# The store of y moved behind the edge rows in SyncE's order, and x, xT, y and the added rows laid out in DRAM as one 2 KB run per partition

## The edit

The block that stores y stands at the end of SyncE's step, behind the loads for stages 2 and 3 and the two transfers of the edge rows, in place of before them. In DRAM, x and out are laid out as (sample, partition, s, column) and xT as (sample, partition, k, column), so that each partition reads or writes 2 KB in one run; the host transposes. The rows that GpSimd adds are stored twice in a row in DRAM, 512 numbers each, and each partition reads one run of 2 KB.

```diff
@@ SyncE, load_x
-                sp.dma_start(x_sb[at.buf][:], x[bass.ds(at.n, 1)].rearrange("o (s p) h -> p (o s) h", p=P)
+                sp.dma_start(x_sb[at.buf][:], x[bass.ds(at.n, 1)].rearrange("o p s h -> (o p) s h")
                              ).then_inc(x_loaded[at.buf], 16)
                 sp.dma_start(rows0_sb[at.buf][:],
-                             rows0[bass.ds(e, 1), 1:3].rearrange("o r h -> (o r) h").partition_broadcast(P)
+                             rows0[bass.ds(e, 1)].rearrange("o r h -> (o r) h").partition_broadcast(P)
                              ).then_inc(x_loaded[at.buf], 16)
@@ SyncE, step
-                        sp.dma_start(xT_sb[:], xT[bass.ds(at.n, 1)].rearrange("o (k p) s -> p (o k) s", p=P)
+                        sp.dma_start(xT_sb[:], xT[bass.ds(at.n, 1)].rearrange("o p k s -> (o p) k s")
                                      ).then_inc(wi_loaded, 16)
...
-                at = At(j, odd, 6)
-                if at.on:
-                    if is_last(at):
-                        for s in range(ST):
-                            sp.wait_ge(ln_step[3], LN_STEPS[3] * at.n + LN_RESID + 2 * (s + 1))
-                            sp.dma_start(out[at.n, s * P:(s + 1) * P], y[at.buf][:, s]).then_inc(y_stored[at.buf], 16)
-                    else:
-                        sp.wait_ge(y_beta_added[at.buf], 16 * (at.use + 1))
-                        passed()
-                        sp.dma_start(out[bass.ds(at.n, 1)].rearrange("o (s p) h -> p (o s) h", p=P), y[at.buf][:]
-                                     ).then_inc(y_stored[at.buf], 16)
                 at = At(j, odd, 2)
...
                     sp.dma_start(p_minus[P - 1:P, 0, :], edges[0:1, 0, :]).then_inc(edges_swapped, 16)
                     sp.dma_start(p_plus[0:1, 1, :], edges[P - 1:P, 1, :]).then_inc(edges_swapped, 16)
+                at = At(j, odd, 6)
+                if at.on:
+                    if is_last(at):
+                        for s in range(ST):
+                            sp.wait_ge(ln_step[3], LN_STEPS[3] * at.n + LN_RESID + 2 * (s + 1))
+                            sp.dma_start(out[at.n, :, s], y[at.buf][:, s]).then_inc(y_stored[at.buf], 16)
+                    else:
+                        sp.wait_ge(y_beta_added[at.buf], 16 * (at.use + 1))
+                        passed()
+                        sp.dma_start(out[bass.ds(at.n, 1)].rearrange("o p s h -> (o p) s h"), y[at.buf][:]
+                                     ).then_inc(y_stored[at.buf], 16)
@@ GpSimd
-                nc.gpsimd.dma_start(target[:], row.partition_broadcast(P).unsqueeze(1).to_broadcast([P, ST, H]),
+                nc.gpsimd.dma_start(target[:].rearrange("p s h -> p (s h)"), row.partition_broadcast(P),
                                     accum_op=ALU.add).then_inc(signal, 16)
...
-                add_row(x_sb[at.buf], rows0[bass.ds(e, 1), 0].rearrange("o h -> (o h)"), x_bias_added[at.buf])
+                add_row(x_sb[at.buf], bias0[bass.ds(e, 1)].rearrange("o h -> (o h)"), x_bias_added[at.buf])
...
-                add_row(y[at.buf], rows[B3_ROW], y_beta_added[at.buf])
+                add_row(y[at.buf], beta3, y_beta_added[at.buf])
@@ host
+        "x": a["x"].reshape(B, ST, P, H).transpose(0, 2, 1, 3),
+        "xT": a["x"].transpose(0, 2, 1).reshape(B, KT, P, S).transpose(0, 2, 1, 3),
+    "bias0": np.tile(l0["bo"], (1, ST)), "beta3": np.tile(l3["ln_beta"], ST)
```

More of the change, by code:

```diff
@@ L99, in stencil_constants, with program @@
     return np.ascontiguousarray(np.stack(tiles, 1)), np.ascontiguousarray(np.broadcast_to(ends, (P, 16)))
-def program(nc, x, xT, indices, dt, wi, wo, rows0, grids, w2, w2_sr, b2a, b2b, rows2, rows, cols2, w3, emb,
+def program(nc, x, xT, indices, dt, wi, wo, rows0, bias0, grids, w2, w2_sr, b2a, b2b, bias2, rows, beta3, cols2, w3, emb,
             down, down_b, up, consts, ends, out):
@@ L278, in _ @@
             sp.dma_start(index_in[:], indices).then_inc(index_loaded, 16)
-            sp.dma_start(xT_sb[:], xT[0].rearrange("(k p) s -> p k s", p=P)).then_inc(wi_ahead, 16)
+            sp.dma_start(xT_sb[:], xT[0]).then_inc(wi_ahead, 16)
             sp.sem_inc(y_stored[0], 16)
@@ L467, in add_layer2_bias @@
                 pool.sem_inc(pool_passed, 1)
-                add_row(x2[at.buf], rows2[bass.ds(c, 1)].rearrange("o h -> (o h)"), x2_bias_added[at.buf])
+                add_row(x2[at.buf], bias2[bass.ds(c, 1)].rearrange("o h -> (o h)"), x2_bias_added[at.buf])
             def add_layer3_beta(at):
@@ L1265 @@
     b2b = np.stack([v.reshape(KT, P).T for v in (l2["b1_nr"], l2["b1_tsr"], l2["b2_sr"], none_h)])
-    rows2 = np.stack([l2["b2_nr"], l2["b2_tsr"], l2["b3_sr"], none_h])
+    bias2 = np.tile(np.stack([l2["b2_nr"], l2["b2_tsr"], l2["b3_sr"], none_h]), (1, ST))
     w3, emb = np.zeros((E3 + 1, P, P + 1), f32), np.zeros((E3, P, 1), f32)
@@ L1275 @@
     arrays = {
-        "x": a["x"], "xT": a["x"].transpose(0, 2, 1),
+        "x": a["x"].reshape(B, ST, P, H).transpose(0, 2, 1, 3),
+        "xT": a["x"].transpose(0, 2, 1).reshape(B, KT, P, S).transpose(0, 2, 1, 3),
         "indices": np.concatenate([a["itok_B_0_7"], a["itok_B_0_2"], a["itok_B_0_15"]]).reshape(1, 3 * B),
-        "dt": a["condB_dt"], "wi": wi, "wo": wo, "rows0": np.stack([l0["bo"], l0["gamma"], l0["beta"]], axis=1),
+        "dt": a["condB_dt"], "wi": wi, "wo": wo, "rows0": np.stack([l0["gamma"], l0["beta"]], axis=1), "bias0": np.tile(l0["bo"], (1, ST)),
         "grids": np.concatenate([a["L1_cond_A_grid"], a["L1_cond_B_grid"]]).reshape(5, ST, P, H).transpose(2, 0, 1, 3),
-        "w2": w2, "w2_sr": blocks_of_rows(l2["w2_sr"]), "b2a": l2["b1_sr"].reshape(NA, P).T, "b2b": b2b, "rows2": rows2,
+        "w2": w2, "w2_sr": blocks_of_rows(l2["w2_sr"]), "b2a": l2["b1_sr"].reshape(NA, P).T, "b2b": b2b, "bias2": bias2,
         "rows": np.stack([l2["gamma"], l2["beta"], l3["ln_gamma"], l3["ln_beta"], l3["up_b"]]),
         "cols2": np.stack([l2["gamma"].reshape(KT, P).T, l2["beta"].reshape(KT, P).T], axis=1),
-        "w3": w3, "emb": emb,
+        "beta3": np.tile(l3["ln_beta"], ST), "w3": w3, "emb": emb,
         "down": blocks_of_rows(down), "down_b": down_b, "up": up,
@@ L1291 @@
         args[name] = nc.dram_tensor(f"in_{name}", value.shape, mybir.dt.from_np(value.dtype), kind="ExternalInput").ap()
-    args["out"] = nc.dram_tensor("out", (B, S, H), F32, kind="ExternalOutput").ap()
+    args["out"] = nc.dram_tensor("out", (B, P, ST, H), F32, kind="ExternalOutput").ap()
     program(nc, **args)
-    return run_bass_kernel_spmd(nc, [given], core_ids=[0]).results[0]["out"]
+    result = run_bass_kernel_spmd(nc, [given], core_ids=[0]).results[0]["out"]
+    return result.transpose(0, 2, 1, 3).reshape(B, S, H)
```

## The computation

```python
# stage 0: one of 8 experts, H 256 -> I 1024 -> H 256
h = gelu(einsum('bsh,bhi->bsi', x, Wi[e]) + bi[e])
r = einsum('bsi,bih->bsh', h, Wo[e]) + bo[e] + x
x = layernorm(r) * gamma[e] + beta[e]
# stage 1: finite differences along rows and columns of the 256x256 field
df = -grad(A * f) + grad2(B * f) * 0.5
x  = maximum(f + df * dt, 0)
# stage 2: one of 3 MLPs (or none), then x + out and a layer norm with gamma, beta
# stage 3: adapter 256 -> 64 -> expert 64x64 -> 256
hidden = gelu(x @ down.T + down_b)
hidden = hidden @ expert_W[d].T + expert_b[d] + domain_emb[d]
y = layernorm(hidden @ up.T + up_b + x) * ln_gamma + ln_beta
```

## The kernel as it stood

| what | value |
|---|---|
| median of 3 runs | 419.85 us (418.39 to 420.72) |
| profiled execution, its own time | 418.84 us |
| its span | 417.2 us |
| TensorE busy | 375.9 us, 90% of the span |
| VectorE busy | 336.3 us, 81% |
| ScalarE busy | 247.2 us, 59% |
| GpSimd busy | 151.8 us, 36% |
| DMA moved | 69.07 MB in 43726 packets, of which 35890 are under 2 KB |
| landing of store of y | median 4.3 us, 256 KB |
| landing of x | median 9.5 us, 256 KB |
| landing of the row added to y | median 10.4 us, 256 KB |
| mean granted clock of TensorE | 0.967 |

### Profiler output for the unedited kernel

One profiled execution on the slowest core, in us unless ns is written; L12 is line 12 of the kernel. 1 busy time (PEld: TensorE's weight loads), 2 busy tenths in 40 slices (PEclk: granted clock), 3 DMA queues, 4 the chain that ended last, 5 costly groups with the idle time before them and its releaser, 6 DMA issues.

```text
span 417.2 us, 9006 instructions
## 1 busy us (share of the span) xinstructions
PE 375.9 (90%) x2342; PEld 328.4 (79%) x2343; DVE 336.3 (81%) x752; ACT 247.2 (59%) x601; POOL 151.8 (36%) x224
## 2 busy tenths in 40 slices
PE   7796996999999599979999997999899999997880
PEld 6786975989898498969898886988698988876650
DVE  1359999999679689988998799899984987987463
ACT  1535383647658185956867493959395674646551
POOL 0101161314234251815362353525250623533442
PEclk9898996999999899989999999999999999999996
DMA  6997792848349591949577394939490771713424
GB/s 195 325 341 244 244 298 42 276 62 284 52 153 192 165 245 24 288 103 288 88 240 145 132 233 169 227 102 255 137 267 16 232 152 16 96 25 59 77 30 105
DMA packets 43726, 69.07 MB, mean 166 GB/s; under 512 B 9266, under 2 KB 35890, under 8 KB 39602
## 3 DMA queue, kind: packets, MB, share of 16 engines
q1 hardware_dynamic: 30194, 55.39, 38.9%
q0 software_dynamic: 12784, 12.32, 23.0%
q10 hardware_dynamic: 720, 1.00, 0.7%
HBM read 64.48 MB, written 4.19 MB: 165 GB/s over the span
## 4 chain that ended last, share of the span: by engine, by line
PE 52%; DMA 12%; DVE 8%; issue 6%; SPq 4%; ACT 4%; POOL 2%; DVEq 0%; ACTq 0%; POOLq 0%
PE o_ps L1055 15%; PE h_ps L1027 12%; DMA y<-in_rows 10%; PE l2o_ps L1027 6%; PE l2h_ps L1027 4%; PE l_ps L1165 3%; PE l_ps L1166 3%; PE l2h_ps L1105 2%; PE pair_ps L1069 2%; DMA p_plus<-edges 2%; PE pair_ps L1157 2%; PE pair_ps L1142 2%; ACT r L549 1%; DVE wi_lo L863 1%; DVE y L807 1%
## 5 line engine op out<-in xcount | busy, mean ns | idle before, releaser
L1055 PE MATMUL o_ps<-wo_sb,hT 128*128 128x256 f32 x512 | 118.3, 386 | 3.1 <-ACT hT L580 3.1
L1055 PEld LDWEIGHTS o_ps<-wo_sb,hT 128*128 128x128 f32 x512 | 96.1, 192 | 16.8 <-issue 3.5
L580 ACT ACTIVATE hT<-h_ps,wo_sb 128x256 f32<-128x256 f32 x128 | 51.9, 473 | 86.6 <-PE h_ps L1027 79.2
L1027 PE MATMUL h_ps<-xT_hi,wi_lo 128*128 128x256 f32 x256 | 73.7, 288 | 4.8 <-DVE wi_lo L863 3.2
L1027 PE MATMUL h_ps<-xT_hi,wi_hi 128*128 128x256 f32 x256 | 73.1, 285 | 0.0
L1027 PE MATMUL h_ps<-xT_lo,wi_hi 128*128 128x256 f32 x256 | 73.1, 285 | 0.0
L416 POOL TENSOR_TENSOR rstd<-mv,minus_half 128x2 f32<-128x2 f32 x16 | 11.1, 696 | 118.3 <-DVE mv L791 118.3
L1027 PEld LDWEIGHTS h_ps<-xT_hi,wi_lo 128*128 128x128 f32 x256 | 49.7, 194 | 5.5 <-issue 5.5
L1027 PEld LDWEIGHTS h_ps<-xT_lo,wi_hi 128*128 128x128 f32 x256 | 49.8, 195 | 0.1
L1027 PEld LDWEIGHTS h_ps<-xT_hi,wi_hi 128*128 128x128 f32 x256 | 49.7, 194 | 0.0
L863 DVE TENSOR_TENSOR wi_lo<-wi_sb,wi_hi 128x512 fp32r<-128x512 f32 x64 | 41.1, 684 | 0.3 <-ACT wi_hi L542 0.3
(11 more groups left out here) (135 smaller groups left out, 891.9 us busy)
## 6 DMA issues: line engine op xcount, KB each, us to landing
wo_sb<-in_wo SPq DMA_DIRECT2D x15, 1028.0 KB, 9.2
wi_sb<-in_wi SPq DMA_DIRECT2D x15, 1024.0 KB, 5.2
xT_sb<-in_xT SPq DMA_DIRECT2D x16, 256.0 KB, 2.7
x_sb<-in_x SPq DMA_DIRECT2D x16, 256.0 KB, 9.5
rows_sb<-in_rows SPq DMA_DIRECT2D x16, 256.0 KB, 10.6
x_sb<-in_rows POOLq DMA_DIRECT2D x16, 256.0 KB, 11.7
x<-in_rows POOLq DMA_DIRECT2D x16, 256.0 KB, 7.4
y<-in_rows POOLq DMA_DIRECT2D x15, 256.0 KB, 10.4
```

What stands on the lines that cost most here:

```text
L580: nc.scalar.activation(hT[at.buf][:, it, :], h_ps[:, it % 4, :], ACT.Gelu, bias=wo_sb[at.buf][:, BI + it:BI + it + 1]).then_inc(h_act, 1)
L1027: mm = nc.tensor.matmul(target, lhs, rhs, start=(n == 0), stop=(n == len(passes) - 1))
L1055: mm = nc.tensor.matmul(o_ps[:, s, :], hT[at.buf][:, it, s * P:(s + 1) * P], wo_sb[at.buf][:, it * H:(it + 1) * H], start=(it == 0), stop= ...
```

## Forecast, written ahead of the run

TensorE was taken to bound most of the middle. About 11 us of edge waits less 2.5 for VectorE, with 1 for the layouts, gave about 9.5 us off 419.85: 410.4 us, in 405 to 417.

## Timing with the edit

Change in run time: -4.2%.

The changed kernel takes 401.07 us (median of 4 runs, 400.18 to 401.49) against 419.12 us for the kernel before (4 runs): a ratio of 0.958, with a 95% interval of 0.951 to 0.965.

The account below looks back on a forecast made before the run.

Parts of the forecast that it names:

- The layouts were priced at 0 to 2 us: Loads, stores and added rows: same bytes in longer runs, few waits on the path; 0 to 2 us saved, mostly first steps.
- The edge transfer would go out as soon as the edges are ready: Stencil's edge rows: transfers leave at about 246.8 and land at about 249.1, 4.5 us earlier, covering about 11 us of waits.
- Its price for the order, 11 less 2 to 3 us: Store moved behind the edge rows: about 11 us of TensorE's edge waits saved, less 2 to 3 us of returning pauses.
- What held the edges was the small loads behind the store: SyncE's step: y stored at 246.78, then loads for stages 2 and 3, so the first edge transfer issued only at 251.33.
- VectorE would take back 2 to 3 us: Middle of the kernel: VectorE busy 23.84 of 25 us, so some pauses return before another product, costing 2 to 3 us.
- The rival, that a TensorE without pauses would be granted a lower clock: Four middle windows falling to 0.93, about 1.8 us longer each, 7 us in all; 422 us; slower by over 0.5%: 0.05.

## Afterwards

### Why the prediction was wrong

The main cause of the measured 18.1 us is the doubled rows: with only the rows that GpSimd adds laid out as one 2 KB run per partition, the kernel took 407.33 us against 421.0, 13.7 us less. Moving the store behind the edge rows adds about 6 us to that (ratio 0.953 with both against 0.967). Counted the other way, the move alone gave 9.3 us and the doubled rows add about 10 to it (0.953 against 0.977); so the doubled rows are the larger part in either order. The layout of x, xT and y adds nothing measurable on top of the two, though alone it gave 4.0 us. The parts don't add up, as they shorten the same waits: the order alone (the store moved and nothing else) gave 9.3 us and the whole layout alone 15.0.

- **The layouts were priced at 0 to 2 us, since they "move the same bytes in longer runs" and few waits on them were thought to be on the path.** This is the step that failed. The bytes are the same, but the accumulating transfers of the added rows took 23.0% of the DMA engines' time before and 18.6% after, with 12784 and 6768 packets. Their landings on x_sb and y went from 11.7 and 10.4 to 10.0 and 9.4 us, and GpSimd's own time to issue one from about 1.23 to 0.90 us. These transfers stand in the chain itself, on which the row added to y is 10% of the span before: the store waited for the row added to y, and the edges for the store. Between the profiles of the kernel before and of the doubled rows alone, the span is 12.4 us shorter (417.2 and 404.8). Of this, 3.2 us had come by TensorE's first product of stage 2, about 2 of them from the rows and the rest chance. Behind that point TensorE's wait for the edge rows fell by 5.3 us, from 11.1 to 5.8, and its busy time by 1.8 us. About 2 us are not put down to anything.
- **The edge transfer would go out as soon as the edges are ready, and the wait of 11.1 us would nearly vanish.** True of the whole change: it goes out 0.1 us after them, and 1.3 us of waits are left. Not true of the order alone, which the prediction argued from: there 5.7 us stayed, since the edge transfer then took 4.4 to 7.5 us on the chain in place of 1.7 (once 3.5), beside the other transfers. Its price for the order, 11 less 2 to 3 us, is near the 9.3 us measured with the order alone, but in part by luck, as only 5.4 us of the wait went. The Trainium skill, page "DMA: Bandwidth & Descriptors", section "Issuing engines are not separate DMA queues", says that transfers from all engines run on the same 16 DMA engines and interleave. By that, a transfer issued into busy engines takes longer; the trace agrees, with the median landing at 3.9 against 1.7 us. Which of the transfers beside it slowed it was not tried apart; with the added rows doubled as well, it landed after 3.0 us.
- **What held the edges was the small loads behind the store.** Right: with the store put between these loads and the edges the kernel took 413.0 us, against 411.1 with the store behind the edges and 420.3 before. So 7.3 of the order's 9.3 us come from the loads; the rest is at the edge of the noise.
- **VectorE would take back 2 to 3 us.** About right in size: TensorE's wait for hB_lo, an operand of stage 2 that VectorE makes, rose from 0.6 to 2.9 us, and all its waits for VectorE from 8.2 to 10.1 us, 1.9 us more.
- **The rival, that a TensorE without pauses would be granted a lower clock.** It had the sign wrong, and its 422 us does not follow from its own terms: 11 us won less 7 us lost leaves 4 us won, and VectorE would have had to take back more than all of it. The 0.93 of the window that was read for it, 185 to 210 us, came behind a pause of 2.2 us before it: the windows of 184 to 188 and 188 to 192 us were granted 0.62 and 0.95. After the pause of 4.6 us that ended at 140 us the clock was 0.58 for 4 us. With the pauses gone, both drops are gone. From these windows, an estimate: the two drops cost 1.7 us each, 3.4 us that the prediction left out of the sum. The other two pauses for the edges, of 2.3 and 2.0 us, had no drop behind them. Nor does the length of a pause decide: with the layout of x, xT and y alone, a pause of 1.9 us was followed by 0.61 for 4 us and one of 2.6 us by 1.00. A third drop does not belong to the edges: behind a wait of 4.4 us for VectorE that the change left at 4.3 us, the windows of 64 to 68 and 68 to 72 us were granted 0.69 and 0.50 before; after the change, 60 to 64 and 64 to 68 us were granted 0.93 and 0.64 and the next one 1.00. All three together account for the mean clock's rise from 0.967 to 0.981 and for most of the fall of the stencil's products, which ran in all three, from 43.1 to 38.6 us. The Trainium skill, page "TensorE: Matmul & The Clock Gate", section "What's actually happening", has the slow clock as the default state and activity as what releases it. The trace agrees in this: each of these three drops stands behind a pause, and the clock came back while TensorE worked.

Three things stay open. Whether the doubled rows help by fewer packets on the DMA engines or by GpSimd's shorter issue was not tried apart; both changed together, but the issue is shorter by only 0.33 us where the landing on y, counted from the start of the issue, is shorter by 1.0. That the pauses made the clock fall is read from the order of events in the traces; no run took away the fall and kept the pause. And why some pauses had a drop behind them and others not is not shown.

### What to carry to other kernels

An accumulating or broadcasting DMA is costed by its packets as well as its bytes: if a small row is repeated within each partition, store it repeated in DRAM, so that each partition reads one run. When such a transfer lies on the chain ahead of a queue's other orders, ask both what stands behind it in program order and what it shares the DMA engines with; an early issue alone buys only part of the lead. When TensorE's pauses go, look at the granted clock behind each of them, and add to the saved idle time what a drop there cost, which shows as a longer mean time of the first products after the pause; here two of the four pauses had one.

### What the runs showed of the hardware

In the queue of accumulating transfers, 6016 packets fewer, of 1 KB made 2 KB, changed its share of the DMA engines' time from 23.0% to 18.5% (the doubled rows alone); in the queue of plain loads and stores the same 6016 packets fewer, of 1 KB made 2 KB likewise, changed its share from 38.9% to 38.0% (x, xT and y alone). A transfer of 1 KB between partitions took 1.7 us on quiet DMA engines and up to 7.5 us beside others. TensorE's clock fell to 0.58 and 0.62 behind pauses of 4.6 and 2.2 us and stayed at 1.00 behind two of 2.3 and 2.0 us in the same execution. The Trainium skill, page "DMA: Bandwidth & Descriptors", section "SWDGE vs HWDGE vs iDMA", says that GpSimd computes a descriptor pair for each operation of its DMAs. The trace fits this as far as it shows it: with half the runs, GpSimd's issue of an added row fell from 1.2 to 0.9 us.
